# Routing moved into the pruned attention of later batches, its fallback at that loop's end, and five tile copies of 32 on VectorE instead of seven

**Trace summary.** One profiled execution on the slowest core, in us unless ns is written; L12 is line 12 of the kernel. 1 busy time (PEld: TensorE's weight loads), 2 busy tenths in 40 slices (PEclk: granted clock), 3 DMA queues, 4 the chain that ended last, 5 costly groups with the idle time before them and its releaser, 6 DMA issues. The chain is left out here.

```text
span 2166.5 us, 28649 instructions
## 1 busy us (share of the span) xinstructions
PE 1894.5 (87%) x8625; PEld 1127.3 (52%) x8625; DVE 1284.1 (59%) x3049; ACT 976.7 (45%) x2515; POOL 610.0 (28%) x781
## 2 busy tenths in 40 slices
PE   7794857899899999892896999999879999999997
PEld 5452534454454454441664666565545656566653
DVE  2483436888988989982453112122267677766655
ACT  4232549999999999970232211111123232323220
POOL 2010005556555555551444000100143122211100
PEclk9897988999999999996666899999989999999999
DMA  5522752112112112203422233434321121100000
GB/s 195 233 88 90 248 191 62 56 55 67 58 51 68 59 48 68 64 29 117 164 88 76 97 125 118 150 112 136 105 75 59 35 64 44 26 20 25 10 10 20
DMA packets 166815, 184.31 MB, mean 85 GB/s; under 512 B 19620, under 2 KB 145819, under 8 KB 165696
## 3 DMA queue, kind: packets, MB, share of 16 engines
q1 hardware_dynamic: 159424, 158.57, 22.4%
q0 software_dynamic: 6144, 16.18, 2.4%
q10 hardware_dynamic: 1152, 8.39, 0.9%
HBM read 118.68 MB, written 58.72 MB: 82 GB/s over the span
## 5 line engine op out<-in xcount | busy, mean ns | idle before, releaser
L746 POOL TENSOR_SCALAR xa_probs<-xa_probs,xa_rinv 128x512 f32<-128x512 f32 x512 | 344.6, 692 | 277.7 <-DVE xa_rinv L793 277.1
L764 ACT ACTIVATE xa_probs<-xa_ps_s,xa_nmax 128x512 f32<-128x512 f32 x512 | 355.1, 722 | 35.1 <-DVE xa_nmax L797 31.0
L797 DVE TENSOR_REDUCE xa_nmax<-xa_ps_s 128x2 f32<-128x1024 f32 x256 | 308.5, 1207 | 56.3 <-PE xa_ps_s L906 56.2
L914 PE MATMUL xa_ps_t<-xa_ident,xa_probs 128*128 128x128 f32 x2048 | 307.0, 283 | 15.0 <-POOL xa_probs L746 5.9
L914 PEld LDWEIGHTS xa_ps_t<-xa_ident,xa_probs 128*128 128x128 f32 x2048 | 229.3, 142 | 150.1 <-ACT xa_probT L681 69.3
L681 ACT ACTIVATE xa_probT<-xa_ps_t 128x512 f32<-128x512 f32 x400 | 245.0, 636 | 21.3 <-PE xa_ps_t L914 21.3
L2270 PE MATMUL ta_ps_e<-k_ew,ta_x5T 128*128 128x512 f32 x512 | 240.3, 604 | 1.6 <-DVE ta_acc L2020 1.6
L906 PE MATMUL xa_ps_s<-xa_k,xa_q 96*128 96x512 bf16 x512 | 159.7, 395 | 63.3 <-ACT xa_probs L764 43.9
L2020 DVE SCALAR_TENSOR_TENSOR ta_acc<-ta_ps_e,ta_gate,ta_acc 128x256 f32<-128x256 f32 x256 | 123.5, 482 | 96.5 <-PE ta_ps_e L2270 90.4
L1461 ACT ACTIVATE ex_hid<-ex_ps_g 128x512 f32<-128x512 f32 x64 | 38.3, 598 | 275.8 <-PE ex_ps_u L1563 275.8
L1517 DVE TENSOR_TENSOR ex_hid<-ex_hid,ex_ps_u 128x512 f32<-128x512 f32 x64 | 44.0, 688 | 185.7 <-ACT ex_hid L1461 185.7
(11 more groups left out here) (356 smaller groups left out, 2968.3 us busy)
## 6 DMA issues: line engine op xcount, KB each, us to landing
xa_q<-scratch_qk_parts SPq DMA_DIRECT2D x192, 64.0 KB, 2.2
xa_k<-scratch_qk_parts SPq DMA_DIRECT2D x192, 64.0 KB, 2.2
scratch_buf<-rec_zeros ACTq DMA_DIRECT2D x8, 1024.0 KB, 11.9
k_wg<-in_L_ffn_Wg SPq DMA_DIRECT2D x16, 512.0 KB, 5.7
k_wu<-in_L_ffn_Wu SPq DMA_DIRECT2D x16, 512.0 KB, 6.1
k_wd<-in_L_ffn_Wd SPq DMA_DIRECT2D x16, 512.0 KB, 6.7
ex_xs<-scratch_buf SPq DMA_DIRECT2D x16, 512.0 KB, 4.9
scratch_results<-ex_out SPq DMA_DIRECT2D x16, 512.0 KB, 3.3
```

Of the source, the lines that this page charges most:

```text
L746: ins = pool.tensor_scalar(probs[h % NP][:, t, :], probs[h % NP][:, t, :], rinv[h % 2][:, t:t + 1], 1.0, ALU.mult, ALU.mult)
L764: ins = act.activation(probs[h % NP][:, t, :], ps_s[j][:, t % 2, :], ACT.Exp, bias=nmax[h % 2][:, t:t + 1], accum_out=rsum[h % 2][:, t:t + 1])
L797: dve.tensor_reduce(nmax[h % 2][:, 2 * j:2 * j + 2], ps_s[j][:, :, :], AX.X, ALU.max, negate=True).then_inc(max_up, 1)
L914: ins = pe.transpose(ps_t[t % 2][:, i * P:(i + 1) * P], probs[(h - 2) % NP][:, i, t * P:(t + 1) * P], ident[:, :])
```

**Starting point.**

- median of three runs: 2172.56 us (2171.55 to 2173.71)
- the profiled execution: 2168.28 us, span 2166.5 us
- busy over the span: PE 1894.5 us (87%), DVE 1284.1 (59%), ACT 976.7 (45%), POOL 610.0 (28%)
- granted PE clock, mean: 0.93 of full speed
- attention, last normalization starts: 1004.74 us
- routing, scatter of the last batch starts: 1155.87 us

**Reference program.**

```python
# pruned attention, 16 heads of 16
scores = softmax(q @ k.T / 4)                    # 512 x 512 a head
col_sum = scores.sum(over queries); keep = top 460 columns
out = (scores * mask(keep)) @ v                  # then @ Wo + bo
x = layernorm(x + out)
# mixture of experts
probs = softmax(x @ Wr); w_topk, e_topk = top_k(probs, 2)
pos = cumsum(one_hot(e_topk)) - 1 ; keep = pos < 1024
buf[e, pos] = x                                  # scatter, before the experts run
combined = x + sum(w * expert_out[e, pos] * keep)
fout = (gelu(rms(x) @ fWg) * (rms(x) @ fWu)) @ fWd + x
x = layernorm(x + where(overflow, fout, combined))
```

**Patch.** Attention and routing become one stage, written out for all heads (no loop instruction). In the heads of batch b the routing of batch b - 2 is done in pieces: row turning and logits in two halves, the softmax, the two best, positions, places, and POOL's scatter one row block a head. Three rounds of eight or sixteen heads without scores follow the last batch; in them the last two batches are routed, and the fallback network runs in eight units, at head slots 130 to 155, from rows that were written to DRAM turned (`xT`). The fallback network's sum with x moves into the weight of x (`route_s`). The row scale of the expert rows is worked out from the layer normalization's variance. `sel`, `before` and `ones` are BF16, and the positions of a batch take five matmuls instead of fourteen. Tile copies on DVE go from 7 of 32 in eight heads to 5. The value tile has one buffer instead of two, x_in two instead of one. The weights of the later stages live in the room of the two `probT` tiles and are loaded when those come free.

```diff
-            return (h, t) in ((0, 0), (1, 1), (1, 2), (2, 0), (3, 0), (5, 1), (6, 1))
+    BY_VECTOR = ((0, 1), (1, 1), (2, 0), (3, 0), (5, 1))
+    FIRST = (130, 131, 133, 135, 142, 144, 150, 154)
...
+        # SP, in its loop over b (0 to B + 1)
+                if b == B:
+                    sp.wait_ge(t_up, 4 * N)
+                    sp.dma_start(fwg, a["L0_ffn_fWg"]...).then_inc(f_ld, 16)
...
+                    for c in range(4):
+                        load_turned(c)
+                if b >= 2:
+                    store_rows(b - 2)
...
+                if b == B:
...
+                    sp.wait_ge(vals_up, 2 * B - 1)
+                    for m in range(2):
+                        k.load_expert(sp, a, m, k_ld)
...
+        # POOL
+            def scatter(b, i):
+                n, t = i // T, i % T
+                if i == 0:
+                    pool.wait_ge(ind_up, b + 1)
+                    pool.wait_ge(fin_up, b + 1)
...
+                pool.indirect_dma_start(out=a["buf"], ..., in_=x_in[b % 2][:, t, :], ...)
...
+                i = (n - 2 * H0 - HU - 5) % H0
+                c = (n - 2 * H0 - HU - 5) // H0
+                if 0 <= c < B and i < 2 * T:
+                    scatter(c, i)
...
+        # ACT, at the end of each head slot
+                if 0 <= b - 2 < B:
+                    if (u, h) in ((0, 4), (0, 6)):
+                        turned_rows(b - 2, h // 2 - 2)
+                    if (u, h) == (1, 0):
+                        act.wait_ge(soft_v, b - 1)
+                        act.activation(ex[:, :, :], lg[:, :, :], ACT.Exp).then_inc(soft_s, 1)
+                if n in FIRST:
+                    gated(FIRST.index(n))
+                if n - 1 in FIRST:
+                    fallback(FIRST.index(n - 1))
...
+        # DVE, at the end of each head slot
+                if route is not None:
+                    if u == 0:
+                        if h == 0:
+                            stats(route)
+                        if h == 2:
+                            finish(route)
+                        if h in (5, 7):
+                            logits(route, h // 2 - 2)
+                        if h == 7:
+                            shifted(route)
+                    else:
+                        # h = 0 shares, 1 best and chosen, 2 positions, 3 places, 4 slots, 5 weights
...
+        # PE
+            def positions(b):
+                pe.wait_ge(sel_up, b + 1)
+                pe.wait_ge(vm_up, min(2 * b + 4, 2 * B))
+                pe.matmul(ps_p[:, :, :], before[:, :], sel[:, :, :], start=True, stop=False)
+                for s in range(T):
+                    ins = pe.matmul(ps_p[:, s + 1:, :], ones[:, :], sel[:, 0:T - s, :], start=False, stop=(s == T - 1))
+                ins.then_inc(pos_up, 1)
+            def gates(c):
+                if c == 0:
+                    pe.wait_ge(fn_up, 4)
+                    pe.wait_ge(exp_up, 2 * N)
...
+            for n in range(N + 3 * H0):
...
+                turn(n - 2, 0)
+                if h == 0 and 2 <= g < 2 * B + 2:
+                    masks(g - 2)
+                if h == 3 and 1 <= g <= 2 * B:
+                    sums(g - 1)
+                scores(n, 1)
+                turn(n - 2, 1)
+                turn(n - 2, 2)
...
+                if route is not None and u == 0:
+                    if h in (4, 6):
+                        turn_rows(route, h // 2 - 2)
+                    if h in (5, 7):
+                        logits(route, h // 2 - 2)
+                if route is not None and (u, h) == (1, 2):
+                    positions(route)
+                scores(n + 1, 0)
...
+                turn(n - 2, 3)
+                if n in FIRST:
+                    gates(FIRST.index(n))
+                if n - 1 in FIRST:
+                    down(FIRST.index(n - 1))
```

More of the change, by code:

```diff
@@ L577, in _, with col, row, __init__ @@
             pairs(pe, body)
-def stage_xattn0(nc, a):
+CAP = 1024
+F = 512
+FF = 128
+def col(ap):
+    return ap.rearrange("p (n o) -> p n o", o=1)
+def row(ap):
+    return ap.rearrange("p (o n) -> p o n", o=1)
+M = 64
+MASKED = -1.0e9
+class Later:
+    def __init__(self, nc, ctx, room):
+        sb = self.carve(room)
+        self.ident, self.mhalf = sb([P, P]), sb([P, T])
+        self.x3 = [sb([P, T, D]) for _ in range(2)]
+        self.m_wq, self.m_wk, self.m_wv = sb([P, DH, P]), sb([P, DH, P]), sb([P, DH, M + 2])
+        self.m_wo, self.m_bo = sb([P, D]), sb([P, D])
+        self.bg, self.dp = sb([P, 1]), sb([P, 1])
+        self.age_i = ctx.enter_context(nc.sbuf_tensor("age_i", [P, 1], mybir.dt.int32))
+        self.age, self.fade = sb([P, 1]), sb([P, S])
+        self.gv, self.masked = sb([P, T, P]), sb([P, S])
+        self.wq, self.wk, self.wv, self.woT = (sb([P, DH, D]) for _ in range(4))
+        self.wqk, self.wvo = sb([P, DH, D]), sb([P, DH, D])
+        self.bq, self.bk, self.bv = (sb([P, DH]) for _ in range(3))
+        self.bqw, self.bvw = sb([P, DH, P]), sb([P, DH, P])
+        self.g_bias, self.cq_w, self.cq_b = sb([P, DH]), sb([P, DH, 2]), sb([P, 1])
+        self.v_bias, self.bo = sb([P, D]), sb([P, D])
+        self.ew, self.eb = sb([P, DH, E, D]), sb([E, D])
+        self.gw, self.gb = sb([P, DH, E]), sb([P, E])
+    def carve(self, room):
+        at = [0]
+        def sb(shape):
+            n = math.prod(shape[1:])
+            piece = room[0:shape[0], at[0]:at[0] + n]
+            at[0] += n
+            if len(shape) == 3:
+                return piece.rearrange("p (a b) -> p a b", b=shape[2])
+            if len(shape) == 4:
+                return piece.rearrange("p (a b c) -> p a b c", b=shape[2], c=shape[3])
+            return piece
+        return sb
+    def experts(self, room):
+        sb = self.carve(room)
+        self.wg, self.wu = ([sb([P, DH, F]) for _ in range(2)] for _ in range(2))
+        self.wd, self.nw = [sb([P, F // P, D]) for _ in range(2)], [sb([P, DH]) for _ in range(2)]
+    def load_expert(self, sp, a, m, done):
+        e, w = m % E, m % 2
+        sp.dma_start(self.wg[w][:, :, :], a["L0_ffn_Wg"][e].rearrange("(h p) f -> p h f", p=P)).then_inc(done, 16)
+        sp.dma_start(self.wu[w][:, :, :], a["L0_ffn_Wu"][e].rearrange("(h p) f -> p h f", p=P)).then_inc(done, 16)
+        sp.dma_start(self.wd[w][:, :, :], a["L0_ffn_Wd"][e].rearrange("(h p) n -> p h n", p=P)).then_inc(done, 16)
+        sp.dma_start(self.nw[w][:, :], a["L0_ffn_norm_wP"][e]).then_inc(done, 16)
@@ L608, in stage_xattn0 @@
         bo = r.sb("bo", [P, D])
-        x_in = r.sb("x_in", [P, T, D])
+        x_in = [r.sb(f"x_in{u}", [P, T, D]) for u in range(2)]
         ident = r.sb("ident", [P, P])
@@ L664, in turning @@
[L664 to L670, removed]
+        pick, found, xb_up, ln, scale_up, root_up, rms_up, fin_up = (r.sem(n) for n in
+            ("pick", "found", "xb_up", "ln", "scale_up", "root_up", "rms_up", "fin_up"))
+        xt_up, xsT_up, xT_st, lg_up, lg_v, soft_v, soft_s, link_v, sel_up, pos_up, pos_v, ind_up = (r.sem(n) for n in
+            ("xt_up", "xsT_up", "xT_st", "lg_up", "lg_v", "soft_v", "soft_s", "link_v", "sel_up", "pos_up", "pos_v", "ind_up"))
@@ L692, in value @@
[L692 to L717, removed]
@@ L726, in _ @@
[L726 to L747, removed]
-                        ins.then_inc(norm_up, 1)
-                    if (u, h) == (1, 2) and since(b, 1):
-                        if isinstance(b, int) and b == 1:
-                            pool.wait_ge(c_ld, 32)
-                        pool.wait_ge(x_ld, 16 * b)
-                        pool.tensor_tensor(x_in[:, :, :], x_in[:, :, :], bo[:, :].rearrange("p (o d) -> p o d", o=1).to_broadcast([P, T, D]),
-                                           ALU.add).then_inc(xb_up, 1)
-            batches(pool, body)
-            root(B - 1)
@@ L1129, in _ @@
             sp.dma_start(k.m_wo[0:M, :], a["L1_attn_Wo"]).then_inc(k_ld, 16)
-            for m in range(2):
-                k.load_expert(sp, a, m, k_ld)
-            def body(b, u, i, more):
-                sp.wait_ge(fo_up, b + 1)
-                sp.dma_start(tok(a["fallback"][b]), fo[u][:, :, :]).then_inc(st[u], 16)
-            rounds(sp, body)
+            store_fallback(6)
+            store_fallback(7)
             sp.wait_ge(k_ld, 16 * 35)
             for u in range(2):
-                sp.wait_ge(st[u], 16 * B // 2)
+                sp.wait_ge(x2_st[u], 16 * B // 2)
+                sp.wait_ge(fo_st[u], 16 * B // 2)
                 sp.wait_ge(sent[u], 16 * 2 * T * B // 2)
@@ L1221, in _, with exponentials @@
-            rounds(act, body)
+            def exponentials(n, j):
+                if n >= N:
+                    return
+                if j == 0:
+                    wait(act, t_up, 4 * (n - NP + 1))
+                act.wait_ge(max_up, 2 * n + j + 1)
+                if n == NP - 1 and j == 0:
+                    act.wait_ge(const_up, 9)
+                for t in (2 * j, 2 * j + 1):
```

(232 more changed lines are left out.)

839 lines of the change are left out of this document (315 added, 524 removed).

**Forecast.** PE, DVE and ACT, each about nine tenths busy, were taken to share attention's limit, with a latency stretch after it. Removing that stretch saves 121 us, a longer period returns 37: net 84 off, 2089 us, range 2058 to 2120.

**Outcome.** Run time went down by 2.7%.

The changed kernel takes 2112.64 us (median of four runs; 2109.29 to 2117.93) against 2172.06 us: the ratio is 0.9731, with a 95% interval of 0.9707 to 0.9755. That is 59 us off; 84 were forecast, and the time lies in the forecast range. (In the profile PE is TensorE, PEld its weight loads, DVE VectorE, ACT ScalarE, POOL GpSimd and SP SyncE.)

The account below looks back on a forecast made before the run.

Parts of the forecast that it names:

- The main cause: Behind attention's last normalization: routing stops being a stretch of its own, stage ends near 1048 us instead of 1169, 121 us off.
- The end of the old stage: Kernel before: last batch's first scatter at 1155.9 us, seven more at about 1.3 us each and the landing, ending near 1169.
- The fallback: End of the stage: first unit ahead of the last pruning search on PE, waiting for late-loaded weights, 8 to 10 us more.
- The term for the last batch's routing: Behind attention's last normalization: turning and logits, softmax and places, scatter, weights and last fallback of the last batch, about 33 us.
- The loop was to grow by 37 us: Attention loop: longer period from copies moved to ACT and routing work on ACT, DVE and PE, 37 us in all.
- The two batches without routing: Attention loop: the two batches that carry no routing get 2 us longer.
- The six batches with routing: Attention loop: each of six batches gets 5 to 6 us longer, with 6 to 9 % idle on each engine.
- The strongest way to a slower end: Every head: routing's round trips stall in-order engines over 1.3 us a head for 96 heads, about 2185 us; chance slower 0.04.

**Why the prediction was right in direction and its gain 25 us too large.**

**The main cause stands.** Routing as a stage of its own left a stretch of 186.3 us between attention's last normalization and the experts; merged, that stretch is 46.6 us. The end of the stage, from attention's last scores to the experts' first product, shrank from 236.7 to 127.1 us, and the attention loop paid 53.2 us for it. 109.6 - 53.2 is the gain but for 0.1 us of small differences elsewhere. With routing and fallback left out of the merged kernel, its loop took 631.6 us, against 629.5 before the change and 681.2 with routing in it: the longer loop is routing work, not the other parts of the change.

**The end of the old stage was put at 1169 us; it was 1191.** The scatter of rows taken for the last batch's, at 1155.87 us, was that of the batch before it; the last one starts at 1174.86. This made the forecast gain 22 us too small.

**The fallback was priced at 8 to 10 us; it cost 40.5.** The prediction saw only the first of the fallback network's eight units standing ahead of the last pruning search on PE. That part was about right: 10.9 us, though the wait was for the unit's rows and not, as predicted, for its weights. The failed step is the overlap of the others: only the last of them was given a little. All of them sit between the steps of the last batch, in the in-order queues of PE, ACT and DVE, and each step of that chain waits for the unit ahead of it. Without the units' arithmetic the end took 86.6 us instead of 127.1. About 5.6 of the 40.5 us (estimate) are PE's clock: the first and last unit's gate products took 6.5 us each, at a granted clock of 0.55 and 0.56 behind waits of 4.4 and 5.1 us, and the second unit's 3.7 us at the full clock. The term for the last batch's routing was well sized: without the units it takes 35.9 us from the last normalization to the experts, and the prediction had 33. This made the forecast gain about 33 us too large (94 us forecast from the last scores to the stage's end, 127.1 measured).

**The loop was to grow by 37 us and grew by 53.2, and the split was wrong.** The two batches without routing were to pay 2 us each, for the tile copies moved to ACT. They paid nothing: from the first head of the first batch to that of the third it is 153.6 us before and after the change. With the old seven copies on DVE put back into the changed kernel the loop took 681.7 us against 682.7. The six batches with routing were to pay 5 to 6 us each and paid 8.7; of that routing makes 8.3, for with routing left out as well as the fallback the loop took 631.6 us and not 681.2. The work was not sized too small: the prediction gave DVE 8 to 9 us of routing a batch, and by the windows DVE works 6.6 us a batch more with routing than without. The failed step is setting that work against the engines' idle share of a whole batch (which the prediction put at 6 to 9%; its rows say 7 to 11). A batch of attention is sixteen heads, and a head's time is set by what happens in that head. In the twelfth to fourteenth head DVE ran the pruning search and routing's places, slots and weights back to back, busy for 18.52 of 19.37 us in one batch, and those three heads took 19.4 us instead of 14.6 with attention alone: 4.8 of the 8.5 us by which routing lengthens a batch. The rest lies in heads 4, 6 and 8 (2.5 us) and 9 to 11 (1.0 us); there DVE also waits, and which wait makes that rest no run took apart.

**The strongest way to a slower end** was round trips that stall each head by over 1.3 us, for a time of 2185 us (by its own terms, 125 us more against 121 saved, it is some 2176). It did not come. DVE's largest wait for ACT in it, 3.0 us a batch for the routing's exponential, was taken away by moving that instruction, and the loop took 681.5 us against 682.7: it was slack, and in part came back as waits for PE. Work on DVE in the heads where it never pauses counted in full: when POOL's bias addition was put two heads earlier, it no longer held a small DVE instruction in the fourteenth head (7.71 to 6.40 us) but held another in the twelfth (6.49 to 7.86).

The three errors, +22, -33 and -16 us, nearly account for the distance between the forecast 84 and the 56.5 of the profiled spans.

That the net came within 25 us owes something to luck: the misread end of the old stage set off 22 us of the other two errors, which go the other way.

What stays open: how much the loop would gain if routing's pieces were moved out of the heads with search rounds; no run tried it. Nor did a run separate what the lower granted clock costs in the loop: over 400 us it is 0.96 with routing and 0.98 without, at most 8 us there (estimate) of the 38 by which the loop grew in such a stretch; in the twelfth to fourteenth head the clock was full.

**What to carry to other kernels.**

When a stage is merged into a pipelined loop, price it slot by slot: add each piece to the busy time of the engine in the slot where it lands, not to the mean share of the loop. Work that is put "in the idle time" behind the last iteration is not free if in-order engines must pass it before the next link of the last chain; look up which instruction stands behind each piece. And before a stage's end is read from a row, check that no further round follows it.

**What the runs showed of the hardware.**

A small copy or tensor_scalar on DVE can be held until an instruction of POOL ends. DVE's copy of 128 x 4 values took 1.46 us instead of 0.15 when POOL's 128 x 1024 addition had started before it, and ended within 0.02 us of POOL's end (735.50 and 735.48 us); with the addition moved, a DVE tensor_scalar of 128 x 32 took 1.53 us instead of 0.16, again to POOL's end. Not every DVE instruction is: its maxima of 128 x 1024 scores took 1.19 to 1.23 us throughout the changed kernel, beside POOL's work or not. The Trainium skill, "SBUF — State Buffer", section "Who interferes with whom", says that the two share a port pair, that copy and tensor_scalar can use it in their fast modes, and that whichever issues second "fully blocks"; the trace agrees, with these numbers.

A loop instruction can cost more for an engine when that engine's work in the body gets less. With five DVE copies for eight heads instead of seven, DVE stood 5.0 us at a turn of the old loop (mean of four, longest 5.2) waiting for nothing the profile shows, and the loop grew by 35.0 us. The instruction queue moved four packets around each of these stalls; with seven copies it moved none from 560 to 950 us. That DVE's instructions were being fetched again is an inference from these numbers; no run isolated it.
